# Layer 0's q, k and v of a two-layer adjacency attention: seven block products instead of eight

**Profile.** How to read it: one execution, slowest core, us unless ns; L and a number is a source line. 1 busy time by engine, 2 the same in 40 slices (tenths; PEclk the granted TensorE clock), 3 DMA queues, 4 the chain that set the end, 5 groups by cost and what they waited for, 6 DMA issues and landing times.

```text
span 2408.4 us, 53556 instructions
## 1 busy us (share of the span) xinstructions
PE 2386.7 (99%) x19252; PEld 1299.0 (54%) x19252; DVE 1450.7 (60%) x4435; ACT 1684.4 (70%) x4111; POOL 1300.5 (54%) x1159
## 2 busy tenths in 40 slices
PE   8999999999999999999999999999999999999998
PEld 4555555555555555555555555555555555555554
DVE  5655566655566656666556665556655666655564
ACT  6867777667776677776677766777667767667773
POOL 3755555555555555555555555555555555555561
PEclk9999999999999999999999999999999999999999
DMA  8765667656677656776566765667655677656663
GB/s 217 148 131 129 130 142 149 135 122 134 133 151 139 127 124 137 152 143 132 128 127 140 153 137 120 131 132 154 141 129 126 132 149 146 134 125 132 136 126 73
DMA packets 938361, 328.09 MB, mean 136 GB/s; under 512 B 886000, under 2 KB 886256, under 8 KB 938096
## 3 DMA queue, kind: packets, MB, share of 16 engines
q1 hardware_dynamic: 935312, 319.43, 63.9%
q10 hardware_dynamic: 2784, 5.24, 0.6%
HBM read 72.88 MB, written 33.55 MB: 44 GB/s over the span
## 4 chain that ended last, share of the span: by engine, by line
PE 92%; DVE 2%; ACT 1%; issue 1%; DMA 1%; POOL 1%; SPq 0%; ACTq 0%; DVEq 0%
PE B L735 78%; PE S L811 7%; PE O L735 7%; DMA probs_t<-halves 1%; ACT probs L533 1%; DMA h0t<-h_halves 0%; DVE rel_halves L703 0%; ACT h L477 0%; DVE masked L669 0%; DVE stats L596 0%; DVE attn L683 0%; ACT halves L541 0%; POOL halves L431 0%; ACT q_st L518 0%; SPq L371 0%
## 5 line engine op out<-in xcount | busy, mean ns | idle before, releaser
L431 POOL TENSOR_TENSOR halves<-probs,halves 128x512 f16<-128x512 f32 x512 | 597.3, 1167 | 563.9 <-ACT halves L541 563.6
L533 ACT ACTIVATE probs<-masked,neg_max 128x256 f32<-128x256 f32 x1024 | 508.3, 498 | 202.5 <-DVE neg_max L669 201.4
L669 DVE CUSTOM_DVE_ANT_0 masked<-S,mask 128x256 f32<-128x256 f32 x1024 | 386.0, 416 | 128.4 <-PE S L811 124.4
L417 POOL TENSOR_TENSOR h_halves<-h,h_halves 128x512 f16<-128x512 f32 x256 | 295.1, 1158 | 162.3 <-ACT h_halves L484 162.3
L735 PE MATMUL B<-wv,h0t 128*128 128x512 f16 x1536 | 352.7, 379 | 2.8 <-DVE wv L626 1.8
L735 PE MATMUL B<-h0t,wq 128*128 128x512 f16 x1536 | 352.8, 379 | 0.4 <-DMA h0t<-h_halves 0.4
L735 PE MATMUL B<-h0t,wk 128*128 128x512 f16 x1536 | 352.5, 379 | 0.0
L735 PE MATMUL B<-wvt,h1t 128*128 128x512 f16 x1488 | 336.8, 379 | 0.0
L735 PE MATMUL B<-h1t,wm 128*128 128x512 f16 x1488 | 336.4, 379 | 0.0
L541 ACT ACTIVATE halves<-probs 128x512 f16<-128x512 f32 x512 | 322.6, 630 | 18.7 <-PE O L735 2.6
L735 PEld LDWEIGHTS O<-v,probs_t 128*128 128x128 f16 x6144 | 246.4, 98 | 120.8 <-DMA probs_t<-halves 5.4
(11 more groups left out here) (79 smaller groups left out, 2973.2 us busy)
## 6 DMA issues: line engine op xcount, KB each, us to landing
x_in<-in_x_dram SPq DMA_DIRECT2D x128, 256.0 KB, 3.1
out_dram<-result SPq DMA_DIRECT2D x126, 256.0 KB, 3.3
x_res<-in_x_dram SPq DMA_DIRECT2D x124, 256.0 KB, 3.3
probs_t<-halves SPq DMA_TRANSPOSE x512, 2.8
h0t<-h_halves SPq DMA_TRANSPOSE x132, 3.2
h1t<-h_halves SPq DMA_TRANSPOSE x124, 3.3
rq<-in_L_gnn_Wq_dram ACTq DMA_DIRECT2D x4, 256.0 KB, 5.2
x_res<-in_L_gnn_Wk_dram ACTq DMA_DIRECT2D x4, 256.0 KB, 6.3
```

Source lines behind the costliest of these rows:

```text
L417: nc.gpsimd.tensor_tensor(h_halves[:, n, 1, :], h[:, n % 2, :], h_halves[:, n, 0, :], ALU.subtract).then_inc(h_low[layer], 1)
L431: nc.gpsimd.tensor_tensor(halves[:, n % RING, 1, :], probs[:, n % 2, :, :].rearrange("p t n -> p (t n)"), halves[:, n % RING, 0, :], ALU.s ...
L533: ins = nc.scalar.activation(probs[:, n % 2, i, :], masked[:, n % 2, i, :], ACT.Exp, bias=neg_max[:, n % 2, i:i + 1], scale=-1.0, accum_ou ...
L669: ins = nc.vector.tensor_tensor_reduce(out=masked[:, n % 2, i, :], in0=S[n % 4][:, i, :], in1=mask[:, i, :], scale=SCORE, scalar=BIG, op0= ...
```

**Old kernel.**

| | before |
|---|---|
| time, median of 2 runs | 2412.11 us |
| span of the profiled execution | 2408.4 us |
| PE busy | 2386.7 us (99%) |
| DVE busy | 1450.7 us (60%) |
| ACT busy | 1684.4 us (70%) |
| POOL busy | 1300.5 us (54%) |
| granted TensorE clock, mean | 1.000 |
| chain that ended last: PE | 92%, of it B 78% |

**Task.**

```python
def attention0(h):                              # 8 heads of 64
    q, k, v = h @ Wq + bq, h @ Wk + bk, h @ Wv + bv
    scores = q_head @ k_head.T / 8 + where(adj == 0, -1e9, 0)
    return softmax(scores) @ v_head             # per graph and head

def attention1(h):
    q, k, v = h @ Wq1.T, h @ Wk1.T, h @ Wv1.T
    rel = adj.T * (q @ k.T)
    rel = rel / norm(rel, axis=2)
    return rel @ v

x = x + attention0(relu(layernorm(x)))
x = x + attention1(relu(layernorm(x)))
```

**Patch.** A 512 x 512 by 512 x 512 product is taken as 2 x 2 blocks of 256, and seven block products (the form with sums 1 to 7) stand for eight. The sums of the blocks of h (h_sum) are formed on VectorE before they are split into halves, those of the weights once at the start. Each of the 21 block products of a pair is 12 matmuls of 128 x 256 into a bank of its own; VectorE adds the products up (u2, u3, u4 and four blocks each for q, k and v), ScalarE writes the high half of a block and GpSimd the low half. The difference of v's biases enters by one more matmul into product 5. h0t has one buffer of seven blocks for two. The one timetable is replaced by an order for each engine, the same in all pairs, without special orders for the last pairs; the first pair's steps are moved ahead.

```diff
+    HALVES = 2
+    BLOCKS = 7
+    HALF = D // 2
+
+    H_OF = {1: 0, 2: 1, 7: 2, 4: 3, 5: 4, 6: 5, 3: 6}
...
+    PERIOD = 72
+    TURN = {
+        "tensor": {
+            "prod": {"k1": 5.62, "k2": 10.81, "k3": 38.24, "k4": 18.56, "k5": 24.67, "k6": 18.35, "k7": 18.01,
+                "q1": 0, "q2": 3.58, "q3": 14.13, "q4": 3.74, "q5": 4.67, "q6": 0.27, "q7": 0.37, "v1": 31.99,
+                "v2": 38.16, "v3": 56.56, "v4": 44.15, "v5": 48.84, "v6": 42.19, "v7": 43.64},
...
+            "h_sum": {(0, 1): -1.16, (0, 2): -1.14, (0, 3): 1.34, (0, 4): -1.03, (1, 1): 8.97, (1, 2): 9.09, (1,
+                3): 9.22, (1, 4): 9.82},
...
+            "low": {"k11": 18.83, "k12": 32.62, "k21": 19.73, "k22": 20.86, "q11": 8.98, "q12": 16.11, "q21":
...
+    BANK, BEFORE = {}, {}
+    ends = {use_of(step): i for i, step in enumerate(TENSOR)}
+    held = [None] * BANKS
+    for step in TENSOR:
+        use = use_of(step)
+        if use is not None and use not in BANK:
+            b = min(range(BANKS), key=lambda i: -1 if held[i] is None else ends[held[i]])
+            BANK[use], BEFORE[use] = b, held[b]
+            held[b] = use
...
+        h0t = sb("h0t", [P, BLOCKS, 2, 2, N], fp16)
...
+                elif kind == "turn0":
+
+                    i, part = n
+                    sp.wait_ge(h0_low, after(H0_LOW, "lo0", ((i, 0), (i, 1)) if part == 0 else ((i, 2),), p))
+                    if p > 0:
+                        sp.wait_ge(product, after(PRODUCT, "prod", [g + j for g in "qkv" for j in
+                                                                    ("1274" if part == 0 else "563")], p - 1))
+                    cs = slice(0, 4) if part == 0 else slice(4, BLOCKS)
+                    cols = h0t[:, cs, :, :, i * P:(i + 1) * P].rearrange("p c a k t -> p (c a k) t")
+                    sp.dma_start_transpose(cols, h0_halves(i, p)[:, cs, :, :].rearrange("p c a n -> p (c a n)"))\
+                        .then_inc(h0_turned[i][part], 16)
...
+                elif kind == "low":
+                    pool.wait_ge(b_high, B_HIGH["high", n, p])
+                    nc.gpsimd.tensor_tensor(block_of(n, 1), block_sum(n), block_of(n, 0),
+                                            ALU.subtract).then_inc(b_low, 1)
...
+                elif kind == "h_sum":
+                    i, which = n
+                    t = h0_tiles(i, p)
+                    if which == 1:
+                        dve.wait_ge(ln_done[0], after(APPLIED0, "apply0", (i, NT + i), p))
+                        nc.vector.tensor_tensor(t[:, 4, :], t[:, 2, :], t[:, 3, :], ALU.add).then_inc(h_summed, 1)
+                    elif which == 3:
+                        dve.wait_ge(h_summed, SUMMED["h_sum", (i, 1), p])
+                        nc.vector.tensor_tensor(t[:, 2, :], t[:, 0, :], t[:, 2, :], ALU.subtract).then_inc(h_summed, 1)
+                    elif which == 2:
+                        dve.wait_ge(h_summed, SUMMED["h_sum", (i, 1), p])
+                        nc.vector.tensor_tensor(t[:, 5, :], t[:, 4, :], t[:, 0, :], ALU.subtract).then_inc(h_summed, 1)
+                    else:
+                        dve.wait_ge(h_summed, SUMMED["h_sum", (i, 2), p])
+                        nc.vector.tensor_tensor(t[:, 6, :], t[:, 1, :], t[:, 5, :], ALU.subtract).then_inc(h_summed, 1)
...
+                elif kind == "u2":
+                    dve.wait_ge(product, PRODUCT["prod", n + "6", p])
+                    if n == "v":
+                        dve.wait_ge(b_done, BLOCK["snap", n, p])
+                    else:
+                        dve.wait_ge(copied, COPIED["snap", n, p])
+
+                    need(dve, b_done, last_use(n, p, "12"))
+                    nc.vector.tensor_tensor(u2, as_block(B[BANK["prod", n + "6", p]]), snap,
+                                            ALU.add).then_inc(b_done, 1)
...
+                elif kind == "u3":
+                    dve.wait_ge(product, PRODUCT["prod", n + "7", p])
+                    dve.wait_ge(b_done, max(BLOCK["u2", n, p], last_use(n, p, "21", "22")))
+                    nc.vector.tensor_tensor(u3, as_block(B[BANK["prod", n + "7", p]]), u2,
+                                            ALU.add).then_inc(b_done, 1)
...
+                    source, other = {"11": ("2", snap), "22": ("5", u3), "21": ("4", u3), "12": ("3", u2)}[which]
...
+                if kind == "prod":
+                    g, j = n[0], int(n[1])
+                    free_bank((kind, n, p))
+                    c = H_OF[j]
...
+                    dst, w = as_block(B[BANK[kind, n, p]]), w0[g]
+                    fresh = True
+                    if g == "v" and j == 5:
+                        if p == 0:
+                            pe.wait_ge(scaled, 4)
+                        nc.tensor.matmul(dst, share[:, :], bvd[:, :].unsqueeze(1).broadcast_to([P, NT, HALF]),
+                                         start=True, stop=False)
+                        fresh = False
+                    for t in range(NT):
+                        if g == "v":
+                            ins = chain(dst[:, t, :], lambda a: h0t[:, c, a[0], a[1], col(t)],
+                                        lambda a: w[:, j - 1, a[0], a[1], :], over_half,
+                                        fresh and t == 0, t == 1)
+                        else:
+                            ins = chain(dst[:, t, :], lambda a: w[:, j - 1, a[0], a[1], col(t)],
+                                        lambda a: h0t[:, c, a[0], a[1], :], over_half,
+                                        fresh and t == 0, t == 1)
+                    ins.then_inc(product, 1)
...
```

More of the change, by code:

```diff
@@ L103, in adjacency_attention_two_layers @@
[L103 to L138, removed]
@@ new lines, in adjacency_attention_two_layers @@
+    SETUP_AT = {
+        "tensor": {
+            "setup_rel": {0: -60},
+            "setup_rv": {0: -59, 1: -58, 2: -57, 3: -56},
+        },
+        "vector": {
+            "small": {0: -60},
[4 rows of a table added]
+            "setup_rq": {0: -51, 1: -50.9, 2: -50.8, 3: -50.7},
+            "setup_rel": {0: -50.1},
+            "setup_rv": {0: -50, 1: -49.9, 2: -49.8, 3: -49.7},
+        },
+        "scalar": {
+            "w_high": {"k0": -54.9, "k1": -54.5, "kt": -54, "q0": -58.9, "q1": -58.5, "qt": -58, "v0": -50.9,
+                "v1": -50.5, "vt": -50},
+            "setup_rq": {0: -51, 1: -50.9, 2: -50.8, 3: -50.7},
+            "setup_rv": {0: -50, 1: -49.9, 2: -49.8, 3: -49.7},
+        },
+        "gpsimd": {
+        },
+        "sync": {
+        },
+    }
@@ L140, in in_order, with turn @@
+    LEFT = ("x_in", "stats0", "variance0", "power0", "scale0", "apply0", "h_sum", "hi0", "lo0", "turn0")
+    def turn(p):
+        if p > 0:
+            return TURN
+        return {engine: {kind: {n: slot - 100 if kind in LEFT else max(slot, -45 + slot / 1000) for n, slot in at.items()}
+                         for kind, at in kinds.items()} for engine, kinds in TURN.items()}
     def in_order(engine):
         order = []
[L143 to L163, removed]
@@ L165, in adjacency_attention_two_layers @@
-    P_COUNT, R_COUNT = counted("q", "k", "v"), counted("rq", "rv", "rel", "out")
-    H_COUNT = counted("rq", "rv")
-    BANKS = 3
-    BANK = {step: i % BANKS for i, step in enumerate(PRODUCTS)}
-    IN_BANK_BEFORE = dict(zip(PRODUCTS[BANKS:], PRODUCTS))
+        for kind, at in SETUP_AT[engine].items():
+            order += [(slot, 0, kind, n, 0) for n, slot in at.items()]
+        for p in range(PAIRS):
+            for kind, at in turn(p)[engine].items():
+                order += [(PERIOD * p + slot, 1, kind, n, p) for n, slot in at.items()]
@@ new lines, in in_order, with counted, after @@
+        return [(kind, n, p) for _, _, kind, n, p in sorted(order, key=lambda step: step[:2])]
+    ENGINES = ("tensor", "vector", "scalar", "gpsimd", "sync")
+    TENSOR, VECTOR, SCALAR, GPSIMD, SYNC = (in_order(engine) for engine in ENGINES)
+    def counted(order, *kinds):
+        return {step: i + 1 for i, step in enumerate(st for st in order if st[0] in kinds)}
+    def after(counts, kind, ns, p):
+        return max((counts[kind, n, p] for n in ns if (kind, n, p) in counts), default=0)
+    PRODUCT = counted(TENSOR, "prod")
@@ new lines, in adjacency_attention_two_layers @@
+    R_PRODUCT = counted(TENSOR, "rq", "rv", "rel", "out")
+    SET_PRODUCT = counted(TENSOR, "setup_rv", "setup_rel")
+    SUMMED = counted(VECTOR, "h_sum")
+    BLOCK = counted(VECTOR, "snap", "u2", "u3", "u4", "block")
+    R_DONE = counted(VECTOR, "rq", "rv", "rel", "out")
+    W_SUM = counted(VECTOR, "w_sum")
+    W_LOW = counted(VECTOR, "w_low")
+    SET_DONE = counted(VECTOR, "setup_rq", "setup_rv", "setup_rel")
+    APPLIED0 = counted(SCALAR, "apply0")
+    H0_HIGH = counted(SCALAR, "hi0")
@@ L285, in adjacency_attention_two_layers @@
         rel_guess = sem("rel_guess")
-        rel_steps = sem("rel_steps")
-        rel_scale = sem("rel_scale")
```

(165 more changed lines are left out.)

732 lines of the change are left out of this document (403 added, 329 removed), and 23 rows, old and new, of tables (PRODUCT_31, PRODUCT_AT, SETUP_AT, TURN).

**Effect.** The kernel now needs 12.1% more time.

The changed kernel takes 2703.1 us (median of two runs, 2700.8 and 2705.4) where the kernel before takes 2412.1: a ratio of 1.1206, with a 95% interval of 1.1188 to 1.1224. It is 291 us slower, and the profiled execution's span is 2698.9 us for 2408.4.

What follows compares the result with a forecast made beforehand. The prediction took TensorE to bound the kernel: 2412 us, less 108 for saved columns, plus 20 for idle at banks and 35 for the two ends, gives 2359 us, with a range of 2318 to 2425.

Steps and rivals of the forecast that it cites:

- TensorE bounds the kernel.: Steady stretch of one pair: TensorE was taken as busy for all of 75.30 us, the other engines for less.
- The saved columns, 3.4 us a pair: TensorE's layer-0 products: 27.7 us a pair for 31.1, which saves 108 us over 32 pairs.
- VectorE about 56 us, GpSimd 53, ScalarE 56, all below 72, so TensorE should still bound.: Busy time a pair of the other engines with the added work, claimed to leave TensorE the bound.
- 0.6 us of idle a pair, from banks that fill twice as fast: TensorE idle at block products, whose banks fill in 1.31 us for 2.59 and drain through sums; about 20 us.
- 35 us for the two ends: Added at start and end: first sums, a wait for the single h0t, and last pairs without their own order.
- The other side: Rival: in-order engines and three banks stall each block product's successor, 4 us idle a pair, about 2465 us; chance 0.14.

**Why the prediction was wrong.**

The main cause of the measured outcome: in every pair TensorE runs out of released work and stands before the third scores, 5.2 us in the pair looked at, until VectorE has made the masks that free their banks. Such waits sum to 177.7 us, TensorE's idle time rose from 21.7 to 314.8 us, and behind the wait for the third scores it runs at a lower clock in all 32 pairs. A pair takes 80.9 us for 74.0. (A pair's scores are four groups of 24 matmuls, and a mask is VectorE's step that adds the adjacency's mask to scores in PSUM.)

- **"TensorE bounds the kernel."** True before: it was busy for all of a pair's 73.9 to 74.0 us (the stretch of 75.30 us that was read as one pair is a little longer than one). After, it is busy 88% of the span, and no single engine bounds the kernel; VectorE is busy 56 us of a pair's 81, ScalarE and GpSimd 53 each.

- **The saved columns, 3.4 us a pair.** The rate was right, 1.31 us for a product of twelve narrow matmuls. At the full clock TensorE needs 71.3 us a pair for 74.0 (measured over two pairs of the kernel with the given-up buffers put back and VectorE's sums and GpSimd's low halves of blocks cut to 16 columns of 256), so 2.7 us are saved and not 3.4. In the changed kernel even these are mostly lost: with the slow clock it is busy 73.4 us a pair, and over the span 2384.1 us for 2386.7.

- **"VectorE about 56 us, GpSimd 53, ScalarE 56, all below 72, so TensorE should still bound."** The three sums were close: 56.4, 53.4 and 53.1 us were measured, means of 28 pairs. The conclusion from them was the step that failed. Shares of busy time say that the work fits, not that it is done when it is needed. Between the last products of probabilities and v of one pair and the third scores of the next, TensorE had 9 us of released work, while VectorE, in its fixed order, went through normalizing, layer 1's statistics, a wait of 1.42 us for GpSimd, five sums of blocks and four masks, and needed 14. Late steps of one pair thus stand ahead of early steps of the next. That this stretch costs time is borne out in part: with three of its sums cut to 16 columns of 256, the kernel took 2664.6 us, 39 less.

- **0.6 us of idle a pair, from banks that fill twice as fast.** It was 7.5 us, and not there. Waits of block products for a bank or a copy out of it are small (14.0 us behind ScalarE's first copy of q and 8.4 behind layer 1's rv in the whole run). The waits are for the masks of the scores, a part of the kernel whose instructions the change hardly touches.

- **What holds the chain.** Moving two masks forward alone moved the wait to v's low half, and the kernel took 2737.0 us. Four buffers of halves for two and memory of its own for rel (with v's weights left unprepared to make room) took it to 2621.3 us; sums of block products over 16 columns of 256 as well, to 2577.9; GpSimd's block low halves over 16 columns too, to 2550.1. So 153 of the 291 us go with buffers that the change gave up to make room (82, some 73 of them steady; the start is also shorter there by v's weights), passes that it added on VectorE (43) and on GpSimd (28), taken away in this order; the sums alone, with the buffers left as they are, gave 65. Of the 137 us that stay, about 75 are steady (a pair of 76.4 us for 74.0, times 31) and the rest are at the ends. That the engines' orders make the steady rest is what is left after the others were taken away; it isn't shown, since the one larger reordering that was run, with the last softmax unit and layer 1's norm ahead, took 2869.6 us. One such order was not tested: SyncE, which issues the transposes, stands 657.2 us at those of the probabilities until TensorE has read an earlier buffer (620.4 with all three parts taken away), a wait that it does not have in the kernel before.

- **The slow clock was not in the sum.** In the pair looked at, the granted clock was 0.83 over the wait and 0.50 over the scores behind it, the lower of its two levels, 1.2 GHz for 2.4: 24 score matmuls took 2.74 us for 1.48, and the block product behind them 2.46 for 1.47. With the wait filled by repeated matmuls, 3.85 us a pair, the mean clock was 1.00 and 0.98 over the two pairs looked at (0.96 without), and the kernel took 2658.6 us, 44 less, with 123 us more work. The Trainium skill's page "TensorE: Matmul & The Clock Gate", section "HAM oscillation — how this bites in real kernels", describes a kernel that waits before each of its steps and therefore starts each at the low clock; the trace agrees, with 2.74 us for 1.48 after a wait of 5.18.

- **35 us for the two ends.** About 76 were measured (291 less 215 steady). The first product of layer 0 starts at 53.6 us for 24.3, behind 21.9 us of waiting for VectorE, which is busy for 24.43 of 25 us there, and near the end TensorE waits 19.6 us for the last pair's transposed activations and then takes 13.0 us for 48 matmuls that take 10.5 in the steady stretch.

- **The other side, "4 us of idle a pair, about 2465 us".** A recurring wait of that kind is what came, but at the scores and not at the block products, with 7.5 us for 4, a slow clock and longer ends on top. It was given a chance of 0.14 because busy time was taken for the bound.

**What to carry to other kernels.**

A change that takes work off the engine that is always busy pays only while the next chain leaves it something to do: before counting the saved columns, follow one tile from a late step of one round to an early step of the next through every in-order engine, and compare that time with the work released on the bounding engine in between. Buffers given up to make room for such a change are part of its price, and were the largest single part found here (82 us, of them some 73 in the steady pairs). Once the bounding engine waits for several us a round, count its slow clock too; filling the wait with dead matmuls and looking at the time is a cheap test of whether the wait is slack and what the clock costs.

**What was not expected of the hardware.**

The same idle place cost more than its length. In the changed kernel the scores behind a wait of 5.18 us took 2.74 us for 1.48. With buffers given back and narrow sums, two waits of 2.68 us in different pairs of one run were followed by different clocks, and the scores took 1.49 and 2.74 us:

```profile
1009.96 1.49 PE L1063 MATMUL S<-k_st,q_st 64*128 64x256 f16 x24 [2.68 <-DVE neg_max L912]
...
1629.82 2.74 PE L1063 MATMUL S<-k_st,q_st 64*128 64x256 f16 x24 [2.68 <-DVE neg_max L912]
```

So at this length the wait alone does not tell what comes behind it; what else decides stays open. And adding work made the kernel faster: 123 us of repeated matmuls put in the wait took 44 us off its time.
